# Opening normalization in halves, a split bias addition and moved GpSimd work in a decoder layer

## Chip, cores and metric

The kernel runs on one core of one Trainium2 chip. The metric is the device time of one execution in microseconds, as the median of several runs. The engines are called PE (TensorE matmuls), PEld (TensorE weight loads), DVE (VectorE), ACT (ScalarE), POOL (GpSimd) and SP (SyncE) in the rows.

## What is computed

The reference is one pre-norm decoder layer on x (16 batches of 128 tokens, 256 wide), with a context of 16 x 128 x 128. Cut to what matters:

```python
x = x + attn(layernorm(x), w_qkv, w_proj, b_proj)          # attention A: 16 heads of 64, fixed point
x = x + xattn(layernorm(x), ctx, Wq, Wk, Wv, Wo, bo)       # attention B: keys and values from the context
x = x + ffn(layernorm(x), wi, wo, lora_As, lora_Bs, top_k) # stage C: two experts with low-rank parts

def layernorm(x): return (x - mean(x)) / sqrt(var(x) + 1e-5)
def make_fxp(x):  return trunc(clip(x, -c, c) * 4096) / 4096   # c = 8 - 1/4096
# attention A: q, k, v, dots, softmax, output, projection + b_proj each go through make_fxp
```

## The kernel before

**Tiling.** The 16 batches are worked in G = 4 groups of GB = 4 batches (512 tokens, TOK). Attention A comes first for all groups, then attention B, then stage C. In an attention the heads are taken in NP = 8 pairs, and one pair is one slot, so a group of attention A is eight slots and the counter n = 8 g + s runs through all slots. A float32 product is made in three matmuls (split3, lines 579 to 581): each operand is held as a high and a low part, and the low part is the difference of the raw value and the rounded high part.

**Order of the work.** Each engine has its own program, written out by hand, with semaphores between them; nothing is scheduled by a planner. An engine works its program strictly in order, so that an instruction that waits holds up everything behind it on that engine. A DMA that an engine issues stands in that engine's program too. The attention of a pair runs LAG = 3 slots behind its scores.

**The opening.** SP and ACT load the four batches of the first group. PE runs filler matmuls on a cleared tile meanwhile (keep_busy, line 586, 20 of them into bank o_ps). DVE makes the statistics of each batch as it lands (norm_stats, line 1279), then the moments of all four (norm_moments, line 1296); POOL makes the reciprocal standard deviation of all four (inv_std: the epsilon step, line 349, then a power of -0.5, line 351); DVE normalizes the four batches (norm_apply, line 1303) and then makes the low part of the first weight block (line 1318). PE transposes each batch as it comes (line 753) and runs five more fillers; ACT copies the transposed halves to xnT_hi (line 1045), DVE makes xnT_lo (line 1323), and the first projection matmul of pair 0 follows (line 579). On POOL's queue three weight DMAs (load_high) come right behind inv_std.

**A slot of attention A.** PE: transposes of the weights of the pair three slots back, q block (a_block, bank a_ps[0]), k block (a_ps[1], which shares the bank pair with the attention's output), v rows (a_rows), the output projection (project_out, p running through the pairs), half of the attention, the scores (score_quarters, line 694), the other half. The k block of a slot waits for a_oi, the rounding of the attention's output in the slot before. DVE: rounding of q and k (to_int, line 1329), clipping of both (line 1334), rounding and clipping of v, the reciprocal of the row sums (a_recip, line 1389), the rounding of the scores (line 1449), of the attention's output (a_out, line 1379), the clipping of the scores (line 1351) and the low part of the output (a_out_low, line 1384). In slot 3 of groups 1 to 3 DVE also adds the bias to the projection of the group before (y_out, line 1396, two halves, both in front of the score rounding with the reciprocal between them). ACT: the signs that the rounding needs (sign_of, line 1050), the exponentials of the slot before in two halves of four (a_exp, line 1065), the signs of the scores (line 1110). In the first group, in slots below 3, the q block of the next pair is made early, and so are its sign and its rounding (early_q on DVE, behind the reciprocal). POOL: the attention weights as integers (a_weights, lines 357 and 362), low parts of weights, the rest of the residual addition.

**From A to B.** In slot 6 of the last group POOL splits the first context tile into high and low part (lines 408 to 410, needed by attention B's first k block), once its DMA has landed. In slot 7 PE transposes the next normalized x (normed_T, line 597), whose second half waits for the last rounding of v (a_ri). In slots 0 and 1 of attention B POOL adds the bias bo to x (b_add_bias, line 466), each time two batches, behind b_weights and a wait for b_olo, which is met at once in the first slots. The DMA for wd_hi stands behind the addition of slot 0. The first three slots of B also finish the last three pairs of attention A: DVE makes their a_out and a_out_low, and PE's projection (line 579 with wp) waits for it.

Of the kernel before, what the change touches and what calls it, by code (L numbers as in the profile page):

```python
# [20 lines left out]
GB = 4  # L21
G = B // GB
TOK = GB * NT
KD = D // P
NP = H // 2
# [29 lines left out]
def build(nc, x, ctxT, wqk, wv, wp, b_proj, wB, bo, wiT, wdT, lora_A, lora_AT, lora_BT, top_i, top_v, out):  # L55
# [113 lines left out]
    def sem(name):  # L169
        return nc.alloc_semaphore(name)  # L170
# [32 lines left out]
    ln_bn, ln_mv, ln_xn, ln_T, ln_hi, ln_lo = (sem(n) for n in ("ln_bn", "ln_mv", "ln_xn", "ln_T", "ln_hi", "ln_lo"))  # L203
    g_veps, ln_x0, w1_hi = sem("g_veps"), sem("ln_x0"), sem("w1_hi")
    c_rh, c_gh, c_hh, c_lh = sem("c_rh"), sem("c_gh"), sem("c_hh"), sem("c_lh")

# [7 lines left out]
    def wait(eng, s, value):  # L214

        if isinstance(value, int) and value <= 0:
            return
        eng.wait_ge(s, value)
# [28 lines left out]
    with nc.Block() as block:  # L247
# [63 lines left out]
        def _(pool):  # L311
# [15 lines left out]
            def make_low(kind, i):  # L327
# [4 lines left out]
                else:  # L332
# [9 lines left out]
            nc.gpsimd.affine_select(out=ident[:, :], in_=ident[:, :], compare_op=ALU.not_equal, fill=1.0,  # L342
                                    base=0, pattern=[[-1, P]], channel_multiplier=1).then_inc(g_const, 1)
            def inv_std(n, scaled=False):

                wait(pool, ln_mv, n + 1)
                nc.gpsimd.sem_inc(g_tick, 1)
                unit = (FIX * GROW) ** -2.0 if scaled else 1.0
                nc.gpsimd.tensor_scalar(veps[:, :], mv[:, :, 1], EPS, unit, ALU.add, ALU.mult).then_inc(g_veps, 1)  # L349
                wait(pool, g_veps, n + 1)  # L350
                nc.gpsimd.tensor_tensor(rstd[:, :], veps[:, :], mhalf[:, :], ALU.pow).then_inc(g_rstd, 1)
# [37 lines left out]
            def a_slot(g, s, first=False, last=False):  # L389
# [16 lines left out]
                if last and s == 6:  # L406
                    pool.wait_ge(ld_ctx, 16)
                    nc.gpsimd.tensor_copy(cT_hi[:, :], cT_raw[:, :]).then_inc(b_chi, 1)
                    pool.wait_ge(b_chi, 1)
                    minus_high(cT_lo, cT_raw, cT_hi, TOK).then_inc(b_clo, 1)  # L410
# [4 lines left out]

            inv_std(0, scaled=True)
            for part in LOW_ORDER[3:6]:
# [69 lines left out]
            def b_slot(g, s, first=False, merging=False):  # L487
# [5 lines left out]
                if not (first and s == 0):  # L493
                    b_weights(NP * g + s - 1, (s - 1) % 2)
                wait(pool, b_olo, NP * g + s - LAG + 1)
                if first and s == 3:
# [78 lines left out]
        def _(pe):  # L575
# [11 lines left out]

            keep_busy(20)
            pe.wait_ge(g_const, 4)
# [442 lines left out]
        def _(act):  # L1032
# [49 lines left out]
            def a_slot(g, s, first=False):  # L1082
# [14 lines left out]
                if first and s == 0:  # L1097
                    high_part(2)
                if not (first and s == 0):
                    a_exp(n - 1, (s - 1) % 2, 1)  # L1100
                if s == NP - 1:
                    xnT_high(g + 1)
                if first and s < LAG:
                    sign_of(g, 3 * s + 3)
# [168 lines left out]
        def _(dve):  # L1273
            V = nc.vector

            def norm_stats(n, g, batches=range(GB)):

                for b in batches:
                    i = V.bn_stats(bn_st[:, b, :], x_sb[:, bass.ds(g * GB + b, 1), :].rearrange("p a d -> p (a d)"))
                if GB - 1 in batches:  # L1280
                    i.then_inc(ln_bn, 1)

            def add_last_rows(b):
# [8 lines left out]

            def norm_moments():

                for b in range(GB):
                    i = V.bn_aggr(mv[:, b, :], bn_st[:, b, :])  # L1296
                i.then_inc(ln_mv, 1)

            def norm_apply(n, g, T_count, batches=range(GB)):
                wait(dve, T_count[0], T_count[1])  # L1300
                wait(dve, g_rstd, n + 1)
                for b in batches:
                    i = V.tensor_scalar(xn[:, b, :], x_sb[:, bass.ds(g * GB + b, 1), :].rearrange("p a d -> p (a d)"),
                                        mv[:, b, 0:1], rstd[:, b:b + 1], ALU.subtract, ALU.mult)
                    if isinstance(n, int) and n == 0:
                        i.then_inc(*((ln_xn, 1) if b == GB - 1 else (ln_x0, 1)))
                if GB - 1 in batches and not (isinstance(n, int) and n == 0):
                    i.then_inc(ln_xn, 1)

            for b in range(GB):  # L1310
                dve.wait_ge(ld_x0[b], 16)
                norm_stats(0, 0, (b,))
            dve.wait_ge(ln_bn, 1)
            norm_moments()
            norm_apply(0, 0, (ln_T, 0))
            dve.wait_ge(w0_hi, 1)
            raw, hi, lo = low_part("qk", 0)
            V.tensor_tensor(lo, raw, hi.bitcast(F32), ALU.subtract).then_inc(w0_lo, 1)

            def xnT_low(n):  # L1320
# [94 lines left out]
            def a_slot(g, s, first=False):  # L1415
# [18 lines left out]
                clipped(g, 3 * s + 2, v_rows(s), ri[:, s % 2, :].rearrange("p (a c) -> p a c", a=2), 1.0)  # L1434
                if not first and s == LAG:
                    y_out(g, (0,))
                if not (first and s == 0):
                    a_recip(n - 1, (s - 1) % 2)
                if not first and s == LAG:
                    y_out(g, (1,))  # L1440
                if s == NP - 1:
# [11 lines left out]
                if lagged:  # L1453
                    a_out_low(n - LAG)

            xnT_low(0)
# [248 lines left out]
```

## Time and profile before

| | us |
|---|---|
| median of 3 runs | 627.6 (627.53 to 627.72) |
| the profiled execution | 627.11 |
| its span, first to last instruction | 625.0 |
| granted TensorE clock over the span | 1.00 |
| busy: PE, PEld, DVE, ACT, POOL | 616.9, 546.0, 507.1, 429.0, 351.7 |

Attention A takes the span to about 270 us, attention B to about 520 us, stage C the rest. The columns of the views are named with the rows below. Times in the rows count from the start of the span.

### The profile page before, as it was taken

To read this page: it belongs to the slowest core of one execution; us is meant where nothing else is said; L and a number is where in the kernel's file an instruction comes from. 1 tells how busy PE (TensorE), PEld (TensorE's weight loads), DVE (VectorE), ACT (ScalarE), POOL (GpSimd) and SP (SyncE) were. 2 spreads that over 40 slices of the span, in tenths; PEclk is the share of its full clock that TensorE was granted. 3 is DMA by queue.
4 is the path that set the end of the run, shared out by engine and by line. 5 is a ranking of instruction groups with operands and counts; after the bars stand their busy time and mean duration, and the time that the engine had idled before them with its cause. 6 is when DMAs were issued, how large, how long until landed. Compare 5 with 4: busy or idle time off the path is not lost.

```text
span 625.0 us, 19913 instructions
## 1 busy us (share of the span) xinstructions
PE 616.9 (99%) x7317; PEld 546.0 (87%) x7317; DVE 507.1 (81%) x980; ACT 429.0 (69%) x1489; POOL 351.7 (56%) x742
## 2 busy tenths in 40 slices
PE   8999999999999999999999999999999999999998
PEld 5789888888889888888999899999989988889987
DVE  6898898988988899977787788767777759788776
ACT  4788888888888888886566777665667644434433
POOL 4899377856777476954688776557456533010100
PEclk9999999999999999999999999999999999999999
DMA  7945000000000000031100000000000000010011
GB/s 219 400 191 204 3 2 3 2 2 2 1 2 2 1 3 6 14 137 69 50 14 8 2 3 19 2 3 3 2 1 3 2 2 2 2 35 13 21 35 34
DMA packets 10037, 23.65 MB, mean 38 GB/s; under 512 B 1618, under 2 KB 6018, under 8 KB 9058
## 3 DMA queue, kind: packets, MB, share of 16 engines
q1 hardware_dynamic: 7794, 14.63, 6.8%
q0 software_dynamic: 1440, 7.08, 3.1%
q8 instruction: 57, 0.93, 0.6%
q10 hardware_dynamic: 720, 0.79, 0.4%
q14 instruction: 26, 0.21, 0.1%
HBM read 20.40 MB, written 2.10 MB: 36 GB/s over the span
## 4 chain that ended last, share of the span: by engine, by line
PE 91%; DVE 2%; issue 1%; ACT 1%; DVEq 0%; ACTq 0%
PE bank L579 14%; PE bank L580 14%; PE bank L581 14%; PE pair L651 10%; PE bank L694 9%; PE pair L579 7%; PE pair L580 6%; PE pair L581 6%; PE bank L827 5%; PE bank L639 2%; PE bank L597 2%; PE bank L969 1%; PE pair L969 1%; PE pair L857 0%; DVE oT_lo L1384 0%
## 5 line engine op out<-in xcount | busy, mean ns | idle before, releaser
L454 POOL TENSOR_SCALAR p_f<-e_sb,rsum 128x128 f32<-128x128 f32 x256 | 93.6, 389 | 38.9 <-DVE rsum L1562 38.3
L362 POOL TENSOR_SCALAR p_int<-e_sb,rsc 128x128 int16<-128x128 f32 x256 | 103.9, 430 | 6.3 <-issue 5.9
L1156 ACT ACTIVATE e_sb<-bank,neg_max 128x128 f32<-128x128 f32 x256 | 91.0, 380 | 0.1
L651 PE MATMUL pair<-aT_sb,v_sb 64*64 64x128 f32 x1920 | 77.0, 275 | 0.0
L1065 ACT ACTIVATE e_sb<-si 128x128 f32<-128x128 int16 x256 | 75.3, 302 | 0.8 <-DVE si L1351 0.8
L1508 DVE TENSOR_REDUCE neg_max<-bank 128x4 f32<-128x512 f32 x64 | 41.2, 685 | 33.9 <-PE bank L694 33.6
L694 PE MATMUL bank<-k_sb,q_sb 64*64 64x128 f32 x2048 | 67.7, 269 | 0.7 <-DVE k_sb L1334 0.6
L651 PEld LDWEIGHTS pair<-aT_sb,v_sb 64*64 64x64 f32 x1920 | 54.4, 132 | 8.3 <-issue 1.3
L694 PEld LDWEIGHTS bank<-k_sb,q_sb 64*64 64x64 f32 x2048 | 58.4, 133 | 2.3 <-DVE k_sb L1334 1.4
L1207 ACT COPY o_raw<-pair 128x512 f32<-128x512 f32 x29 | 17.0, 586 | 60.3 <-PE pair L651 60.3
L1449 DVE SCALAR_TENSOR_TENSOR si<-s_sgn,bank 128x512 int16<-128x512 bf16 x64 | 43.2, 680 | 18.6 <-ACT s_sgn L1110 18.4
L1110 ACT ACTIVATE s_sgn<-bank 128x512 bf16<-128x512 f32 x64 | 37.9, 598 | 28.0 <-PE bank L694 28.0
L1156 ACT ACTIVATION_READ_ACCUMULATOR e_sb<-bank,neg_max 128x1 f32 x256 | 56.0, 219 | 0.0
L1065 ACT ACTIVATION_READ_ACCUMULATOR e_sb<-si 128x1 f32 x256 | 49.6, 194 | 0.0
L1329 DVE SCALAR_TENSOR_TENSOR ri<-sgn,bank 128x512 int16<-128x512 bf16 x64 | 43.4, 678 | 2.4 <-ACT sgn L1050 1.5
L349 POOL TENSOR_SCALAR veps<-mv 128x4 f32<-128x4 f32 x12 | 3.3, 274 | 73.3 <-DVE mv L1296 73.2
L1256 ACT CAST oT_hi<-hid 128x512 fp32r<-128x512 f32 x30 | 18.6, 621 | 35.6 <-DVE hid L1635 35.6
L1521 DVE COPY aT_sb<-bank 128x512 f32<-128x512 f32 x61 | 39.4, 685 | 4.2 <-PE bank L827 4.0
L1050 ACT ACTIVATE sgn<-bank 128x512 bf16<-128x512 f32 x64 | 38.7, 604 | 4.9 <-PE bank L581 4.0
L357 POOL TENSOR_TENSOR rsc<-rsum,growth 128x8 f32<-128x8 f32 x32 | 6.5, 205 | 56.6 <-DVE rsum L1389 56.6
L579 PE MATMUL bank<-wp_hi,oT_lo 128*128 128x256 f32 x128 | 36.6, 286 | 0.7 <-DVE oT_lo L1384 0.5
L579 PE MATMUL bank<-wv_hi,xnT_lo 128*128 128x256 f32 x128 | 36.1, 282 | 0.8 <-ACT aT_sb L1055 0.8
(195 smaller groups left out, 2132.3 us busy)
## 6 DMA issues: line engine op xcount, KB each, us to landing
wB_raw<-in_wB SPq DMA_DIRECT2D x1, 3072.0 KB, 15.6
wB_hi<-in_wB POOLq DMA_DIRECT2D x1, 3072.0 KB, 11.1
wqk_raw<-in_wqk SPq DMA_DIRECT2D x8, 256.0 KB, 7.9
x_sb<-in_x SPq DMA_DIRECT2D x3, 512.0 KB, 16.1
out<-x_sb SPq DMA_DIRECT2D x6, 256.0 KB, 2.3
wqk_hi<-in_wqk POOLq DMA_DIRECT2D x5, 256.0 KB, 8.3
wp_raw<-in_wp SPq DMA_DIRECT2D x1, 1024.0 KB, 12.3
wp_hi<-in_wp POOLq DMA_DIRECT2D x1, 1024.0 KB, 8.5
```

What stands on the lines that cost most here:

```text
L362: i = nc.gpsimd.tensor_scalar(p_int[:, half, t, :], e_sb[:, half, t, :], rsc[:, half, t:t + 1], -0.5, ALU.mult, ALU.add)
L454: i = nc.gpsimd.tensor_scalar(p_f[:, half, t, :], e_sb[:, half, t, :], rsum[:, half, t:t + 1], 0.0, ALU.mult, ALU.add)
L579: pe.matmul(out_, wl, mh, start=first, stop=False, **kw)
L580: pe.matmul(out_, wh, ml, start=False, stop=False, **kw)
L581: return pe.matmul(out_, wh, mh, start=False, stop=last, **kw)
L651: last = pe.matmul(o_pair[hh * DH:(hh + 1) * DH, side, b * P:(b + 1) * P], v_sb[at, 2 * side + b, h0:h0 + DH], aT_sb[at, GB * hh + 2 * sid ...
L694: last = pe.matmul(s_ps[hh][rows * DH:(rows + 1) * DH, b * P:(b + 1) * P], q_sb[hh * DH:(hh + 1) * DH, s % 2, at:at + DH], k_sb[hh * DH:(h ...
L1065: last = nc.scalar.activation(e_sb[:, half, t, :], si[:, i, j * P:(j + 1) * P], ACT.Exp, scale=1.0 / FIX, accum_out=sums[:, t:t + 1])
L1156: last = nc.scalar.activation(e_sb[:, (s - 1) % 2, t, :], s_ps[hh][:, (t % 4) * P:(t % 4 + 1) * P], ACT.Exp, bias=neg_max[:, t:t + 1], sca ...
L1329: V.scalar_tensor_tensor(ri[:, m % 2, :], sgn[:, m % 2, :], -0.5, a_ps[m % 3][:, :], ALU.mult, ALU.add).then_inc(a_ri, 1)
L1449: V.scalar_tensor_tensor(si[:, i, :], s_sgn[:, i, :], -0.5, s_ps[i][:, :], ALU.mult, ALU.add).then_inc(a_si, 1)
L1508: V.tensor_reduce(neg_max[:, half], s_ps[hh][:, :].rearrange("p (a t) -> p a t", a=GB), AX, ALU.min).then_inc(b_mx, 1)
```

## The change

- **Opening.** The first group's normalization is worked in two halves. DVE takes the moments of batches 0 and 1 behind the third statistics, those of batches 2 and 3 behind the fourth; POOL (first_inv_std) does an epsilon step and a power for each half, two columns each; DVE normalizes batches 0 and 1, makes the low part of the first weight block, and normalizes batches 2 and 3. PE's first fillers are 13 instead of 20.
- **Signs.** In slots 1 and 2 of the first group ACT takes the sign of the next pair's q between the two halves of the exponentials instead of behind both.
- **Bias of attention A.** In slot 3 of groups 1 to 3 DVE's y_out of the first half stands behind the reciprocal, that of the second half at the end of the slot.
- **Context tile.** In slot 6 of the last group POOL waits for a_fx of 95 (the clipping of k in slot 7) before it splits the context tile.
- **Bias of attention B.** In the first three slots of B POOL waits for a_olo, the low part of attention A's output of that slot, counted from 30 on, before the additions.

The diff, with the declarations of the new semaphores left out:

```diff
@@ gpsimd
+            def first_inv_std():
+                for j in range(2):
+                    at = slice(2 * j, 2 * j + 2)
+                    pool.wait_ge((ln_m0, ln_mv)[j], 1)
+                    nc.gpsimd.tensor_scalar(veps[:, at], mv[:, at, 1], EPS, (FIX * GROW) ** -2.0, ALU.add,
+                                            ALU.mult).then_inc(g_v0, 1)
+                    pool.wait_ge(g_v0, j + 1)
+                    nc.gpsimd.tensor_tensor(rstd[:, at], veps[:, at], mhalf[:, at], ALU.pow).then_inc(g_r0, 1)
+                pool.wait_ge(g_r0, 2)
+                nc.gpsimd.sem_inc(g_veps, 1)
+                nc.gpsimd.sem_inc(g_rstd, 1)
...
                 if last and s == 6:
                     pool.wait_ge(ld_ctx, 16)
+                    wait(pool, a_fx, BLOCKS * G - 1)
                     nc.gpsimd.tensor_copy(cT_hi[:, :], cT_raw[:, :]).then_inc(b_chi, 1)
...
-            inv_std(0, scaled=True)
+            first_inv_std()
...
-                wait(pool, b_olo, NP * g + s - LAG + 1)
+                if first and s < LAG:
+                    pool.wait_ge(a_olo, NP * G + s - LAG + 1)
+                else:
+                    wait(pool, b_olo, NP * g + s - LAG + 1)
@@ tensor
-            keep_busy(20)
+            keep_busy(13)
@@ scalar, a_slot
                     high_part(2)
+                if first and 0 < s < LAG:
+                    sign_of(g, 3 * s + 3)
                 if not (first and s == 0):
                     a_exp(n - 1, (s - 1) % 2, 1)
                 if s == NP - 1:
                     xnT_high(g + 1)
-                if first and s < LAG:
+                if first and s == 0:
                     sign_of(g, 3 * s + 3)
@@ vector
+                elif isinstance(n, int) and n == 0 and 1 in batches:
+                    i.then_inc(ln_b0, 1)
...
-            def norm_moments():
-                for b in range(GB):
+            def norm_moments(batches=range(GB)):
+                for b in batches:
                     i = V.bn_aggr(mv[:, b, :], bn_st[:, b, :])
-                i.then_inc(ln_mv, 1)
+                i.then_inc(ln_mv if GB - 1 in batches else ln_m0, 1)
...
-                wait(dve, g_rstd, n + 1)
+                if isinstance(n, int) and n == 0:
+                    wait(dve, g_r0, 2 if GB - 1 in batches else 1)
+                else:
+                    wait(dve, g_rstd, n + 1)
...
                 norm_stats(0, 0, (b,))
+                if b == 2:
+                    dve.wait_ge(ln_b0, 1)
+                    norm_moments((0, 1))
             dve.wait_ge(ln_bn, 1)
-            norm_moments()
-            norm_apply(0, 0, (ln_T, 0))
+            norm_moments((2, 3))
+            norm_apply(0, 0, (ln_T, 0), (0, 1))
             dve.wait_ge(w0_hi, 1)
             raw, hi, lo = low_part("qk", 0)
             V.tensor_tensor(lo, raw, hi.bitcast(F32), ALU.subtract).then_inc(w0_lo, 1)
+            norm_apply(0, 0, (ln_T, 0), (2, 3))
@@ vector, a_slot
-                if not first and s == LAG:
-                    y_out(g, (0,))
                 if not (first and s == 0):
                     a_recip(n - 1, (s - 1) % 2)
                 if not first and s == LAG:
-                    y_out(g, (1,))
+                    y_out(g, (0,))
...
                 if lagged:
                     a_out_low(n - LAG)
+                if not first and s == LAG:
+                    y_out(g, (1,))
```

## Rows read from the trace of the kernel before

**Rows 1.** The page's busy line: us, share of the span, instructions.

```profile
PE 616.9 (99%) x7317; PEld 546.0 (87%) x7317; DVE 507.1 (81%) x980; ACT 429.0 (69%) x1489; POOL 351.7 (56%) x742
```

**Rows 2.** Stretch table: length, busy PE, PEld, DVE, ACT, POOL, granted clock, DMA.

```profile
290.00:500.00 210.00, 210.00 (x2867) 189.97 (x2866) 162.00 (x296) 141.19 (x570) 135.83 (x309) 1.00 0.03 8
```

**Rows 3.** Timeline of PE: start, us, line, operation, tiles; idle before and releaser.

```profile
1.31 5.93 PE L586 MATMUL pair<-s_sgn 128*128 128x512 bf16 x20 [1.31 <-POOL s_sgn L337]
...
10.49 0.47 PE L579 MATMUL bank<-xnT_hi,wqk_lo 128*128 128x512 f32 x1 [0.30 <-DVE xnT_lo L1323]
...
32.12 0.39 PE L579 MATMUL bank<-wv_hi,xnT_lo 128*128 128x256 f32 x1 [0.82 <-ACT aT_sb L1055]
32.34 0.28 PE L580 MATMUL bank<-wv_lo,xnT_hi 128*128 128x256 f32 x1
...
266.97 0.65 PE L597 MATMUL bank<-ident,xn 128*128 128x128 f32 x4 [0.27 <-DVE ri L1329]
...
280.57 0.39 PE L579 MATMUL bank<-wp_hi,oT_lo 128*128 128x256 f32 x1 [0.52 <-DVE oT_lo L1384]
```

**Rows 4.** Chain of waits in order of time, score matmuls: start, us, what.

```profile
167.53 0.87 PE bank L694 x32
176.01 0.87 PE bank L694 x32
...
234.01 0.87 PE bank L694 x32
242.40 0.87 PE bank L694 x32
250.57 0.87 PE bank L694 x32
```

**Rows 5.** Timeline of DVE and POOL, opening.

```profile
4.13 1.08 DVE L1279 BATCH_NORM_STATS2 bn_st<-x_sb 128x6 f32<-128x256 f32 x3 [0.19 <-DMA x_sb<-in_x]
5.25 0.38 DVE L1296 BATCH_NORM_AGGREGATE mv<-bn_st 128x2 f32<-128x6 f32 x4
...
6.11 1.03 POOL L351 TENSOR_TENSOR rstd<-veps,mhalf 128x4 f32<-128x4 f32 x1
...
7.18 1.43 DVE L1303 TENSOR_SCALAR xn<-x_sb,mv,rstd 128x256 f32<-128x256 f32 x4 [1.55 <-POOL rstd L351]
...
8.53 0.68 DVE L1318 TENSOR_TENSOR wqk_lo<-wqk_raw,wqk_hi 128x512 fp32r<-128x512 f32 x1
```

**Rows 6.** One line's instructions, the power: ns min/median/max, first and last start.

```profile
L351 POOL TENSOR_TENSOR rstd<-veps,mhalf x12: 1012/1036/1407, 6.1 to 578.8; 128x4 f32<-128x4 f32 x12
```

**Rows 7.** Timeline of PEld, the later fillers' weight loads.

```profile
4.27 2.47 PEld L586 LDWEIGHTS pair<-s_sgn 128*128 128x128 bf16 x12 [0.27 <-issue]
```

**Rows 8.** Timeline of ACT and DVE, slot 1 of the first group.

```profile
23.25 0.57 ACT L1050 ACTIVATE sgn<-bank 128x512 bf16<-128x512 f32 x1
...
23.38 0.20 DVE L1389 RECIPROCAL rsum<-sums 128x8 f32<-128x8 f32 x1 [0.78 <-ACT e_sb L1065]
23.91 0.69 DVE L1329 SCALAR_TENSOR_TENSOR ri<-sgn,bank 128x512 int16<-128x512 bf16 x1 [0.33 <-ACT sgn L1050]
```

**Rows 9.** Timeline of DVE, slot 3 of group 2.

```profile
168.96 0.64 DVE L1396 TENSOR_TENSOR raw_b<-bank,bias_a 128x512 f32<-128x512 f32 x1
```

**Rows 10.** Timeline of POOL and DVE, end of attention A.

```profile
264.41 1.62 POOL L323 TENSOR_TENSOR cT_lo<-cT_raw,cT_hi 128x256 fp32r<-128x256 f32 x2
...
265.36 0.96 DVE L1334 TENSOR_SCALAR k_sb<-ri 128x512 f32<-128x512 int16 x1
```

**Rows 11.** One line's instructions, the clipping: ns min/median/max.

```profile
L1334 DVE TENSOR_SCALAR k_sb<-ri x32: 406/420/965, 15.0 to 265.4; 128x512 f32<-128x512 int16 x32
```

**Rows 12.** Timeline of POOL and DVE, slot 1 of attention B.

```profile
278.52 1.45 POOL L466 TENSOR_TENSOR x_sb<-x_sb,bias_b 128x256 f32<-128x256 f32 x2
...
278.92 1.60 DVE L1384 TENSOR_TENSOR oT_lo<-oi,oT_hi 128x512 fp32r<-128x512 int16 x1 [0.76 <-ACT oT_hi L1080]
```

**Rows 13.** Instructions of one tile, oT_lo: ns min/median/max.

```profile
L1384 DVE TENSOR_TENSOR oT_lo<-oi,oT_hi x32: 676/693/1598, 39.7 to 293.8; 128x512 fp32r<-128x512 int16 x32
```

More of the change, by code:

```diff
@@ L204, in build @@
     g_veps, ln_x0, w1_hi = sem("g_veps"), sem("ln_x0"), sem("w1_hi")
+    ln_b0, ln_m0, g_v0, g_r0 = sem("ln_b0"), sem("ln_m0"), sem("g_v0"), sem("g_r0")
     c_rh, c_gh, c_hh, c_lh = sem("c_rh"), sem("c_gh"), sem("c_hh"), sem("c_lh")
```

## The prediction

> **What bounds the kernel now.** I began with the busy line of the page [rows 1]: TensorE is busy for 616.9 of the 625.0 us of the span, so all its idle time is 8.1 us, and no reordering of the other engines can win more than a part of that. A stretch table says where it is not to be sought: from 290 to 500 us TensorE is busy for 210.00 of 210.00 us [rows 2], so what it gains earlier moves this block forward and reaches the end, and so does what it loses. Then I read TensorE's own waits in the timeline [rows 3]: an idle stretch before the first projection matmul at 10.49 us, 0.82 us at 32.12, 0.27 at 266.97 (the transposes that end attention A) and 0.52 at 280.57 (the first slots of attention B). Last I took the starts of the score matmuls from the chain of waits, since a late start inside a slot shows there as a longer distance: a plain slot of attention A is 8.17 us (242.40 to 250.57), but 167.53 to 176.01 is 8.48 and 234.01 to 242.40 is 8.39 [rows 4]. These are the places that the change touches.
>
> The sum is made on the profiled execution, span 625.0, its own time 627.11; the median of the runs is 627.6, so 0.5 us more. I subtract the sum from the median.
>
> **Part by part.**
>
> *Normalization in halves.* Now all four statistics (three of them 1.08 us together) and all four moments (0.38) come first, the moments end at 5.63, and GpSimd's power starts at 6.11, 0.48 later, and takes 1.03; VectorE's four normalizing instructions end at 7.18 + 1.43 = 8.61, and the low part of the weights starts at 8.53 [rows 5]. The last of the four sets the end, as its transposes must be done before either half of xnT exists. After the change the first moments are ready one statistic (0.36) and half the moments (0.19) sooner, at 5.08, and the first power starts at 5.56. The unknown is a power of two columns instead of four: by half it would be 0.52, by a fixed cost 1.03. Nothing in the trace shows another width; I take 0.6, near the half, since a power worked element by element should follow the count, with something for the start. Then the first two normalizations run from 6.20 to 6.92, the low part (0.68) to 7.60, the last two to 8.32, less the 0.08 overlap that the row shows at each of two joints: 8.16. The second power ends about 7.1 and is covered by the low part. Gain 0.45 at most; I take 0.4. At the other end, two powers of 1.03 with some 0.3 between them for the second epsilon step (an estimate from the 0.48 ahead of the first) put the last two at 7.95 to 8.67, a loss of 0.1; and if the second is stretched to the 1.41 that the slowest of twelve took [rows 6], a loss of 0.45. The two extra GpSimd instructions and their waits lie in this chain. Behind the power in GpSimd's queue stand three weight DMAs (load_high); the last power ends between 7.1 and 8.3 us instead of 7.14, and what they bring belongs to pairs 3 and 4 and to the third part of v, used slots later.
>
> *13 fillers instead of 20.* The 20 ran from 1.31 to 7.24, the last twelve at 0.21 each [rows 3, 7]; seven fewer end near 5.8. With halves the first transposes could start near 6.6, but the last batch sets the end, so fillers up to 7.24 would not delay it. I cost this edit at nothing; the cover is the wait for the last batch. Its risk is the clock, a rival below.
>
> *Next queries' sign amid exponentials* (slots 1 and 2 of the first group). The sign at 23.25 takes 0.57 and is followed by VectorE's conversion of q at 23.91, which idled 0.33 for it [rows 8]. But VectorE is strictly in order, and the reciprocal stands ahead of that conversion; it waits for both halves of the exponentials (0.78 idle, start 23.38). With the sign between them the second half ends up to 0.57 later, the reciprocal starts near 23.9, and the conversion follows it near 24.0. ScalarE's total is the same. So I expect no gain and a loss of 0.1 (bounds 0 and 0.2 for two slots); the wait for a sign becomes one for sums.
>
> *Bias addition split.* In slot 3 of groups 1 to 3 both additions (0.64 the second [rows 9]) stand ahead of the score conversions and of the attention output's rounding (a_out). TensorE's k block of slot 4 waits for that rounding, as both use the pair banks. The excess over a plain slot is 0.31 and 0.22 us [rows 4], in groups 2 and 3. Put after everything of slot 3, the second addition takes 0.64 out of that chain, more than either stall. Queued behind it now are q and k of slot 4, at most 0.64 later, and the projection of slot 4, which overwrites the bank only behind three blocks of matmuls. Gain 0.53 (bounds 0.3 and 0.6: ScalarE's sign of the scores may end last next).
>
> *Context work behind VectorE's k.* GpSimd splits the first context tile from 264.41 on (1.62), and beside it VectorE's clipping of k takes 0.96 where the median is 0.42 [rows 10, 11]. The last v conversion follows, and the second transposes wait 0.27 for it [rows 3]. Behind a_fx of 95 the two GpSimd instructions start after k; q and k are then short, and up to 0.54 comes back. Gain between 0.27 and 0.54, I take 0.4. Queued behind the wait on GpSimd is the last slot's weight work, which has to wait for the reciprocal behind v anyway. The first context matmul comes only in the slot after, behind B's first q block.
>
> Here a rule is weighed. The row shows k slowed by 0.54, not by the whole 1.62 of its neighbour. The Trainium skill, SBUF — State Buffer, section "SBUF: two separate sides", says that the two engines share a port pair as an exclusive lock: the one that starts first holds it for the instruction and the other fully blocks. By it the moved work would block the clipping of v instead, for as long as a GpSimd instruction lasts; that is the second rival.
>
> *First bias of attention B.* The addition to x (two instructions, 1.45 from 278.52) runs beside oT_lo, which takes 1.60 instead of the median 0.69, from 278.92; TensorE is done with v at 280.05, and its projection starts at 280.57, idle 0.52 [rows 3, 12, 13]. With the wait for a_olo the addition can only start behind oT_lo, which then ends at 279.61, before TensorE is done with v. The gain is at least 0.52; the issue distance adds some, as a matmul's tail overlaps its successor, up to the 0.91 of the stretch. I take 0.65. Behind the wait stand the DMA for wd_hi, needed a whole group later, and b_weights of slot 0, whose sums VectorE makes only after its k and v copies; the addition has those copies as its time, and 279.6 + 1.45 = 281.1.
>
> Sum: 0.4 - 0.1 + 0.53 + 0.4 + 0.65 = 1.88, so 627.6 - 1.9 = 625.7 us.
>
> **Rivals.** About 0.2%, 1.25 us, is what a measurement of this kernel can tell from no change; the border is 626.35.
>
> 1. *The power has a fixed cost.* The opening then gives -0.1 to -0.45 instead of +0.4 [rows 5, 6]: sum 1.38 to 1.03, 626.2 to 626.6. For it: all twelve powers have the same width, so nothing excludes it. Against it: 1.03 us is much for four columns unless it grows with them.
>
> 2. *The moved GpSimd work meets other VectorE work.* If the clipping of v takes 0.54 more, as that of k did [rows 10], xnT_lo and with it the first slot of B come later and of the 0.4 some 0.1 is left; half of the bias of B (0.3) and 0.3 of the split stay: 0.4 - 0.1 + 0.3 + 0.1 + 0.3 = 1.0, 626.6. For it: both places show a stretched neighbour [rows 10, 12]. Against: what comes next on VectorE is no more on the chain.
>
> 3. *The clock falls in the pause: slower.* The first eight fillers took 2.96 us (1.31 to 4.27), 0.37 each, which belongs to the 1.2 GHz level (512 columns there are 0.43, the first ones overlap); from then on 0.21, which is 2.4 GHz [rows 3, 7]. Now TensorE pauses from about 5.8 to 6.6 and again before the third batch. If the clock falls there, the transposes (0.15, an estimate) and the five later fillers (5 x 0.22 = 1.1) take longer; the fillers ended 0.30 before the first block [rows 3], so it starts at 10.49 - 0.30 - 0.4 + 1.25 = 11.04, 0.55 later. With another 2.96 us at half rate 1.48 more are lost. Opening -2.03, sign -0.1, the rest +1.58: 0.55 slower, 628.2. It decides once the low level lasts more than 1.8 us of work past the first block. Against it: after the idle 0.82 at 32.12 the second matmul of 256 columns took 0.28 [rows 3], where the low level would need another 0.1 for its columns alone. The Trainium skill, TensorE: Matmul & The Clock Gate, section "Part 1: The HAM clock gate", says that the default is the throttled state, that activity releases it and that an idle stretch brings it back. By it a part-filled pause is no idle stretch, and the trace agrees as far as 0.82 us goes.
>
> 4. *The opening gives more.* The 0.82 at 32.12 hangs on GpSimd and ScalarE work that might start sooner: 0.8 more, 624.9.
>
> **How the numbers follow.** Forecast 0.62 (its own range 625.1 to 626.3), rival 1 0.14, rival 2 0.10, rival 3 0.08, rival 4 0.06. Faster by over 0.2%: 0.62 + 0.06 + 0.06 of rivals 1 and 2 = 0.74. Slower by over 0.2% needs rival 3 with 1.4 us more at half rate: 0.04. Within 0.2%: the rest, 0.22. The range goes from rival 4, 624.8, to the bad bounds of rivals 1 and 2, 627.0 (all lower bounds without rival 3 give -0.45 - 0.2 + 0.3 + 0.1 + 0.52 = 0.27, 627.3, seldom all at once).
>
> **What would show it.** In the changed profile: two powers of about 0.6 us each, and the first projection matmul near 10.1; all fillers after 4.3 at 0.21; the reciprocal near 23.5 and no idle time for the sign behind it; slots at 8.17 where 8.48 and 8.39 stand; the clipping of k at 0.42 and no wait before the second transposes; oT_lo at 0.69 and no wait before the projection. A power of 1.0 us, a v or xnT_lo on which TensorE waits, or matmuls at half rate past 5 us would make the prediction wrong.

## The result, and the profile after

| | before | changed |
|---|---|---|
| median of 6 runs each | 627.66 us (627.53 to 627.88) | 625.22 us (624.95 to 625.34) |
| the profiled execution | 627.11 | 625.15 |
| its span | 625.0 | 623.1 |

The ratio is 0.9963, 95% interval 0.9952 to 0.9973: faster by 2.44 us by the medians and by 1.9 by the spans of the two profiles.

The page's busy line of the changed kernel answers to [rows 1]:

```profile
PE 615.5 (99%) x7310; PEld 545.4 (88%) x7310; DVE 504.8 (81%) x980; ACT 428.5 (69%) x1489; POOL 349.8 (56%) x744
```

TensorE has 7.6 us of idle time in place of 8.1, and its busy time is 1.4 us less. The fillers, seven fewer, are 0.72 of that (5.93 to 5.21). Most of the rest is waiting that the rows count as busy time: slot 3 of group 3 shrinks from 8.39 to 8.16, and a stretch table has TensorE busy for all of it in both kernels. To see where the end moved, take the starts of the score matmuls of both profiles from the timeline and subtract; a difference that changes between two lines of this table was won or lost between them.

| score matmuls of | before | changed | difference |
|---|---|---|---|
| pair 0, group 0 | 16.24 | 15.86 | -0.38 |
| slot 3, group 0 | 34.51 | 34.11 | -0.40 |
| slot 3, group 2 | 167.35 | 167.02 | -0.33 |
| slot 4, group 2 | 175.83 | 175.16 | -0.67 |
| slot 3, group 3 | 233.83 | 233.21 | -0.62 |
| slot 4, group 3 | 242.22 | 241.37 | -0.85 |
| slot 7, group 3 | 268.04 | 266.70 | -1.34 |
| slot 0, attention B | 275.17 | 273.83 | -1.34 |
| slot 1, attention B | 282.69 | 280.90 | -1.79 |
| last of attention B | 501.76 | 499.88 | -1.88 |

So between these two profiles the opening gave 0.38, the signs nothing, the split bias 0.34 + 0.23, the context work 0.49 and the bias of attention B 0.45. The rest is drift of less than 0.1 in either direction.

The timeline of TensorE in the changed kernel answers to [rows 3]:

```profile
1.30 5.21 PE L604 MATMUL pair<-s_sgn 128*128 128x512 bf16 x13 [1.30 <-POOL s_sgn L338]
6.71 0.67 PE L771 MATMUL bank<-ident,xn 128*128 128x128 f32 x4 [0.19 <-DVE xn L1328]
7.96 0.76 PE L771 MATMUL bank<-ident,xn 128*128 128x128 f32 x4 [0.59 <-DVE xn L1328]
...
10.11 0.47 PE L597 MATMUL bank<-xnT_hi,wqk_lo 128*128 128x512 f32 x1 [0.30 <-DVE xnT_lo L1352]
...
31.74 0.39 PE L597 MATMUL bank<-wv_hi,xnT_lo 128*128 128x256 f32 x1 [0.84 <-ACT aT_sb L1073]
...
265.25 1.04 PE L615 MATMUL bank<-ident,xn 128*128 128x128 f32 x8
...
280.90 1.10 PE L712 MATMUL bank<-k_sb,q_sb 64*64 64x128 f32 x32 [0.16 <-ACT e_sb L1176]
```

Look at three things. The 13 fillers end at 6.51, so they took 0.40 each on average: most of them ran at the low level (0.43 each), which the forecast did not expect. The eight transposes at 265.25 stand in one row, where those of before were broken by a wait. And ahead of the second scores of attention B stands a wait that is new, for ScalarE's exponentials.

The timeline of VectorE, GpSimd and ScalarE in the opening answers to [rows 5]:

```profile
5.39 0.72 POOL L353 TENSOR_TENSOR rstd<-veps,mhalf 128x2 f32<-128x2 f32 x1
6.15 0.73 DVE L1328 TENSOR_SCALAR xn<-x_sb,mv,rstd 128x256 f32<-128x256 f32 x2 [0.52 <-POOL rstd L353]
6.24 0.62 ACT L1058 CAST wqk_hi<-wqk_raw 128x512 fp32r<-128x512 f32 x1 [2.82 <-DMA wqk_raw<-in_wqk]
6.47 0.70 POOL L353 TENSOR_TENSOR rstd<-veps,mhalf 128x2 f32<-128x2 f32 x1
6.89 0.69 DVE L1346 TENSOR_TENSOR wqk_lo<-wqk_raw,wqk_hi 128x512 fp32r<-128x512 f32 x1
7.50 0.73 DVE L1328 TENSOR_SCALAR xn<-x_sb,mv,rstd 128x256 f32<-128x256 f32 x2
```

A power of two columns takes 0.70 and 0.72, of four 1.03 [rows 5]. ScalarE's cast of the weights, which waits for their DMA, ends at 6.86, just as VectorE starts on their low part at 6.89.

The same view at the end of attention A answers to [rows 10], and in slot 1 of attention B to [rows 12]:

```profile
264.14 0.42 DVE L1363 TENSOR_SCALAR k_sb<-ri 128x512 f32<-128x512 int16 x1
264.71 0.61 POOL L423 CAST cT_hi<-cT_raw 128x512 fp32r<-128x512 f32 x1 [1.55 <-DVE k_sb L1363]
265.41 1.61 POOL L324 TENSOR_TENSOR cT_lo<-cT_raw,cT_hi 128x256 fp32r<-128x256 f32 x2
265.64 0.78 DVE L1363 TENSOR_SCALAR v_sb<-ri 128x512 f32<-128x512 int16 x1
...
277.57 0.69 DVE L1413 TENSOR_TENSOR oT_lo<-oi,oT_hi 128x512 fp32r<-128x512 int16 x1 [0.76 <-ACT oT_hi L1098]
278.18 0.68 DVE L1524 COPY k_sb<-pair 128x512 f32<-128x512 f32 x1
278.48 1.43 POOL L481 TENSOR_TENSOR x_sb<-x_sb,bias_b 128x256 f32<-128x256 f32 x2 [1.27 <-DVE oT_lo L1413]
278.82 0.69 DVE L1507 COPY v_sb<-bank 128x512 f32<-128x512 f32 x1
```

The clipping of k is back at 0.42 and oT_lo at 0.69. GpSimd's work now stretches the clipping of v (0.78), and TensorE does not wait for that.

### The profile page after: what moved, and what is told of

It is laid out like the page before. It is cut to its first block, busy times and chain, and to the rows that moved or that the text cites. A ratio compares the mean times of both kernels' runs of the same rounds, so it can differ in the third digit from the quotient of the medians.

```text
span 623.1 us, 19905 instructions
## 1 busy us (share of the span) xinstructions
PE 615.5 (99%) x7310; PEld 545.4 (88%) x7310; DVE 504.8 (81%) x980; ACT 428.5 (69%) x1489; POOL 349.8 (56%) x744
## 4 chain that ended last, share of the span: by engine, by line
PE 94%; ACT 2%; DVE 2%; issue 1%; DMA 0%; POOL 0%; SPq 0%; ACTq 0%; DVEq 0%
PE bank L597 15%; PE bank L598 15%; PE bank L599 15%; PE pair L669 10%; PE bank L712 9%; PE pair L597 7%; PE pair L598 7%; PE pair L599 7%; PE bank L845 5%; PE bank L657 3%; PE bank L615 2%; ACT e_sb L1083 1%; PE bank L987 1%; PE pair L987 1%; PE pair L875 0%
```

## Experiments

All kernels are edits of the changed one. The landing of the first input moves from profile to profile (first statistics between 3.39 and 3.94), so effects of a few tenths are read from distances inside a profile: from the first statistics to the first projection matmul, and from one score matmul to the next.

**One part taken back at a time.** The second half of the bias addition in front again:

```diff
+                if not first and s == LAG:
+                    y_out(g, (0,))
                 if not (first and s == 0):
                     a_recip(n - 1, (s - 1) % 2)
                 if not first and s == LAG:
-                    y_out(g, (0,))
+                    y_out(g, (1,))
...
-                if not first and s == LAG:
-                    y_out(g, (1,))
```

> The changed kernel with both halves of y_out put back ahead of the score rounding in slot 3. Theory (the second addition delays a_out, on which the k block of slot 4 waits): the score starts into slot 4 come back to 8.4 to 8.5 us in group 2 and 8.3 to 8.4 in group 3 (8.14 and 8.16 in the changed kernel), the span goes from 623.1 to 623.7. Rival (these stalls came from how far VectorE had drifted behind, and the position of the addition is not what removed them): the slots stay at 8.14 to 8.17 and the span at 623.1, give or take 0.15.

Measured: 626.04 us, ratio 0.9976 (0.9966 to 0.9986). The timeline of TensorE shows the long slot of group 2 again, 8.48 us:

```profile
167.44 1.05 PE L712 MATMUL bank<-k_sb,q_sb 64*64 64x128 f32 x32
...
175.92 1.05 PE L712 MATMUL bank<-k_sb,q_sb 64*64 64x128 f32 x32
```

In group 3 the distance is 8.21 against 8.16, so only 0.05 came back there. The split is worth 0.34 in group 2 for certain; the 0.23 of group 3 was not reproduced. The rounding of the attention's output, on which the k block of slot 4 waits, tells the two groups apart in the timeline of VectorE:

```profile
170.19 0.68 DVE L1408 SCALAR_TENSOR_TENSOR oi<-o_sgn,pair 128x512 int16<-128x512 bf16 x1
...
236.41 0.68 DVE L1408 SCALAR_TENSOR_TENSOR oi<-o_sgn,pair 128x512 int16<-128x512 bf16 x1
```

It starts 2.75 behind the scores of slot 3 in group 2 and 2.45 in group 3. In the changed kernel it is 2.42 in both, and before it was 2.76 and 2.65, so each long slot is long by about as much as this rounding is late. That is the forecast's chain; but VectorE came into the slot sooner in group 3 here (its rounding of v starts 0.53 ahead of the scores, 0.34 before), so the addition in front held little up. Why it came sooner, no run shows.

Without the context work's wait:

```diff
-                    wait(pool, a_fx, BLOCKS * G - 1)
```

> The changed kernel without the wait of GpSimd's context work for a_fx. Theory (the context work stretches the clipping of q and k and so delays the last rounding of v): the clipping of k takes 0.8 to 1.0 us again, the last slot of attention A 9.4 to 9.5 instead of 9.02, the span 623.6. Rival (the gain came with VectorE being earlier after the split bias addition): the slot stays within 0.1 of 9.02, the span at 623.1.

Measured: 625.97 us, 0.9978 (0.9968 to 0.9988). The timelines of VectorE and TensorE have both rows of before again:

```profile
264.88 0.96 DVE L1362 TENSOR_SCALAR k_sb<-ri 128x512 f32<-128x512 int16 x1
...
266.50 0.66 PE L614 MATMUL bank<-ident,xn 128*128 128x128 f32 x4 [0.23 <-DVE ri L1357]
```

The scores of slot 7 are 9.49 behind those of slot 6, 9.02 in the changed kernel: 0.47.

Without the bias' wait in the first slots of attention B:

```diff
-                if first and s < LAG:
-                    pool.wait_ge(a_olo, NP * G + s - LAG + 1)
-                else:
-                    wait(pool, b_olo, NP * g + s - LAG + 1)
+                wait(pool, b_olo, NP * g + s - LAG + 1)
```

> The changed kernel without the wait of GpSimd's bias addition for a_olo. Theory (the addition stretches oT_lo, which the projection waits for): oT_lo takes 1.5 to 1.6 us again and the score distance into slot 1 of attention B is 7.5 instead of 7.07, the span 623.5 to 623.6. Rival (the stretch comes from something that starts with the slot, not from the addition): oT_lo stays near 0.69 or the distance at 7.07.

Measured: 626.00 us, 0.9977 (0.9967 to 0.9986). In the timeline of VectorE two rows matter, one from attention B and one from the opening:

```profile
7.15 0.69 DVE L1343 TENSOR_TENSOR wqk_lo<-wqk_raw,wqk_hi 128x512 fp32r<-128x512 f32 x1 [0.38 <-ACT wqk_hi L1055]
...
278.06 1.60 DVE L1410 TENSOR_TENSOR oT_lo<-oi,oT_hi 128x512 fp32r<-128x512 int16 x1 [0.76 <-ACT oT_hi L1095]
```

oT_lo is at 1.60 again and the second scores are 7.52 behind the first (7.07 changed): 0.45. The first row is a hint for later: here the weights came late, and VectorE stood still for them with the second half of the normalization behind it.

The whole normalization at once, with 20 fillers:

```diff
-            first_inv_std()
+            inv_std(0, scaled=True)
...
-            keep_busy(13)
+            keep_busy(20)
...
-            norm_moments((2, 3))
-            norm_apply(0, 0, (ln_T, 0), (0, 1))
+            norm_moments()
+            norm_apply(0, 0, (ln_T, 0))
...
-            norm_apply(0, 0, (ln_T, 0), (2, 3))
```

> The changed kernel with the opening's normalization in one piece again and 20 fillers, everything else as changed. Theory (the opening is worth what the first projection matmul starts earlier, 0.38, and carries to the end): first projection matmul at 10.5 instead of 10.11, span 623.5. Rival (a later wait swallows the opening's gain): matmul at 10.5 and span 623.1, give or take 0.15.

Measured: 625.94 us, 0.9976 (0.9966 to 0.9986); 6.93 from the first statistics to the first projection matmul, 6.97 before, 6.62 in the changed kernel. In the nine profiles with the halves in the changed order this distance runs from 6.49 to 6.97, so the gain of the opening goes from nothing to 0.48.

The medians of these four kernels lie 0.72 to 0.82 above the changed kernel's 625.22, together 3.07, more than the whole change gave. Their profiles also have a later opening (first scores at 16.09 to 16.17, against 15.86) and more drift over the plain slots, and the changed kernel was not run beside them. So the price of a part is read from the distances and not from these medians.

**The early sign.** Does it gain nothing because the reciprocal stands in front of the conversion? Four kernels on one chip: the changed kernel again,

> The changed kernel once more, as the measure for the other runs beside it. From the first bn_stats to the first projection matmul 6.5 to 6.6 us, as in two of three profiles with that opening; 7.0 if the first weight block lands late, since its low part now stands between the two halves of the normalization. Score distances as in the first profile (8.14, 8.16, 9.02, 7.07 where the kernel before has 8.48, 8.39, 9.51, 7.52); span 623 to 623.4.

the sign behind all exponentials,

```diff
-                if first and 0 < s < LAG:
-                    sign_of(g, 3 * s + 3)
...
-                if first and s == 0:
+                if first and s < LAG:
                     sign_of(g, 3 * s + 3)
```

> The changed kernel with the next queries' sign behind all exponentials again in slots 1 and 2 of the first group. Theory (the reciprocal ahead of q's rounding waits for both halves, so the early sign gains nothing): the conversion of q of slot 2 starts 0 to 0.1 sooner against the first projection matmul than in the changed kernel, and the scores of slots 2 and 3 stand the same within 0.1. Rival (the early sign takes a wait off the chain of the opening): the scores of slots 2 and 3 come 0.2 to 0.5 later.

the early sign kept and the reciprocal put behind the conversion,

```diff
-                if not (first and s == 0):
+                if not (first and s < LAG):
                     a_recip(n - 1, (s - 1) % 2)
...
                     early_q(g, s + 1, n + 1)
+                if first and 0 < s < LAG:
+                    a_recip(n - 1, (s - 1) % 2)
```

> The changed kernel with VectorE's reciprocal behind the early conversion of the next q in slots 1 and 2 of the first group. Theory (the reciprocal's wait for the sums is what keeps the early sign from paying): the conversion starts about 1 us sooner, the scores of slot 2 come 0.3 to 0.6 and those of slot 3 0.3 to 1 sooner against the first projection matmul, span 622.3 to 622.8. Rival (ScalarE's signs of the scores and the weights on GpSimd bound these slots): scores within 0.15 of the changed kernel.

and both edits together.

> The reciprocal behind the early conversion as in the run beside it, but the sign behind all exponentials. Theory: now the conversion waits for the sign and the reciprocal for the conversion, so nothing is gained against the changed kernel and the reciprocal is 0.6 us later; scores within 0.15 of the changed kernel or up to 0.2 later. Rival (the order of the two on VectorE alone decides): the same gain as with the early sign.

| | median us | ratio to before | span of the profile | scores of pair 0 | slot 2 behind slot 1 | slot 3 behind slot 2 | slot 4 behind slot 3 |
|---|---|---|---|---|---|---|---|
| changed | 624.98 | 0.9959 (0.9945 to 0.9973) | 623.3 | 16.11 | 6.17 | 6.61 | 8.54 |
| sign late | 625.21 | 0.9964 (0.9952 to 0.9977) | 623.5 | 16.09 | 6.19 | 6.64 | 8.53 |
| reciprocal behind | 624.80 | 0.9956 (0.9939 to 0.9973) | 622.8 | 15.93 | 5.46 | 6.60 | 8.97 |
| both | 625.29 | 0.9964 (0.9952 to 0.9977) | 623.2 | 15.85 | 6.32 | 6.54 | 8.55 |

The early sign alone moves nothing: 0.02 and 0.03. In the changed kernel the timeline of VectorE shows why; it answers to [rows 8]:

```profile
23.48 0.20 DVE L1418 RECIPROCAL rsum<-sums 128x8 f32<-128x8 f32 x1 [1.26 <-ACT e_sb L1083]
23.60 0.68 DVE L1358 SCALAR_TENSOR_TENSOR ri<-sgn,bank 128x512 int16<-128x512 bf16 x1
```

The 0.33 that the conversion idled for its sign is gone, and the reciprocal in front of it idles 1.26 instead of 0.78. With the reciprocal behind, the same view has no idle time at all there:

```profile
22.45 0.69 DVE L1358 SCALAR_TENSOR_TENSOR ri<-sgn,bank 128x512 int16<-128x512 bf16 x1
23.17 0.70 DVE L1363 TENSOR_SCALAR q_sb<-ri 128x512 f32<-128x512 int16 x1
23.79 0.19 DVE L1418 RECIPROCAL rsum<-sums 128x8 f32<-128x8 f32 x1
```

Counted from the scores of pair 0 the conversion starts after 6.52 in place of 7.74 (from 16.11 to 23.85 in the table's first kernel). The scores of slot 2 come 0.71 sooner, slot 4 takes 0.43 back, and about 0.28 stays to the end. Without the early sign the reciprocal's new place gains nothing. Each edit needs the other.

**What ends next in attention B.** Two of the eight exponentials of the first pair left out, so that pair's output lacks them:

```diff
-                    for t in range(GB * hh, GB * hh + GB):
+                    for t in range(GB * hh, GB * hh + (2 if first and s == 1 and hh == 1 else GB)):
```

> The changed kernel with two of the eight exponentials of the first pair of attention B left out (slot 1 of B; the output of that pair is then not the reference's). Theory: behind the removed wait for oT_lo, ScalarE's exponentials of that pair end next (they still read the banks that the second scores write), and this wait took 0.2 to 0.3 of the 0.65 that the bias was to give. Then the second scores of B stand at 6.76 to 6.85 from the first (7.07 in the changed kernel, 7.52 before), no wait on e_sb stands ahead of them, and the span falls by about 0.25. Rival: the wait on e_sb is only the last of several that end together (the copies of q and k, VectorE): the distance stays at 7.0 to 7.1 and another tile is named.

Measured in one run: 625.01 us, span 622.8. The second scores of B in the timeline of TensorE, without a wait in front, 6.73 behind the first (7.07 changed):

```profile
274.03 1.05 PE L712 MATMUL bank<-k_sb,q_sb 64*64 64x128 f32 x32
...
280.76 1.05 PE L712 MATMUL bank<-k_sb,q_sb 64*64 64x128 f32 x32
```

So ScalarE's exponentials were next, and they cost 0.34. The last kernel of this section reaches the same 6.73 with nothing left out, by taking the copy of q off ScalarE.

**The fillers.** 4 instead of 13:

```diff
-            keep_busy(13)
+            keep_busy(4)
```

> The changed kernel with 4 fillers ahead of the first transposes in place of 13. In the changed kernel the fillers ran at 0.43 each, the low level, until 5.9 in one profile and until 3.9 in another of the same code. Theory: TensorE comes to its high level only after it has been kept busy; with 4 fillers (over at about 3.1) and an empty stretch behind them the transposes and the first projection blocks run at the low level, 0.43 and more for 512 columns of bf16 and 0.6 to 0.8 for a projection matmul that took 0.39, and the first scores come 0.5 to 2 later than in the changed kernel, measured from the first statistics. Rival: the level rises by itself or the five later fillers lift it in time; every matmul from the first projection on at 0.39 to 0.47, and the first scores within 0.2.

Measured in one run: 626.55 us, span 624.4. The timeline of TensorE:

```profile
1.30 1.89 PE L604 MATMUL pair<-s_sgn 128*128 128x512 bf16 x4 [1.30 <-POOL s_sgn L338]
6.71 2.35 PE L771 MATMUL bank<-ident,xn 128*128 128x128 f32 x8 [3.52 <-DVE xn L1328]
8.86 2.34 PE L604 MATMUL pair<-s_sgn 128*128 128x512 bf16 x5
10.63 0.99 PE L597 MATMUL bank<-xnT_hi,wqk_lo 128*128 128x512 f32 x1
11.42 0.63 PE L598 MATMUL bank<-xnT_lo,wqk_hi 128*128 128x512 f32 x1
```

The first four fillers ran at the low level (0.43 apart), and after an idle stretch of 3.52 us so did everything up to the third projection matmul: five fillers took 2.34 (1.24 changed), and the first scores came at 17.27, 1.41 later. In the second profile of the changed kernel, where the last of the 13 fillers ran at the high level, that level outlasted idle stretches of 1.10 and 0.87 us. Whether the longer pause or the fewer fillers did it, this run does not tell apart.

**The low part of the weights last.** Behind both halves of the normalization:

```diff
             norm_apply(0, 0, (ln_T, 0), (0, 1))
+            norm_apply(0, 0, (ln_T, 0), (2, 3))
             dve.wait_ge(w0_hi, 1)
...
-            norm_apply(0, 0, (ln_T, 0), (2, 3))
```

> The changed kernel with the low part of the first weights behind both halves of the normalization on VectorE, not between them. Theory: the low part between the halves holds the second half up by its own 0.6 to 0.7 and ties it to the landing of the weights; behind both, the second half waits only for the second power. From the first statistics to the first projection matmul 6.2 to 6.4 (6.62 in the changed kernel), idle time of 0.2 to 0.4 on rstd ahead of the second half, none on wqk_hi there, span 0.2 to 0.4 lower, 622.8 or so. Rival: the low part then ends last itself or the second power does: 6.5 to 6.7 and the same span.

Measured: 624.81 us, 0.9960 (0.9945 to 0.9975), span 622.7. The timeline of VectorE:

```profile
6.14 0.74 DVE L1328 TENSOR_SCALAR xn<-x_sb,mv,rstd 128x256 f32<-128x256 f32 x2 [0.52 <-POOL rstd L353]
7.20 0.73 DVE L1328 TENSOR_SCALAR xn<-x_sb,mv,rstd 128x256 f32<-128x256 f32 x2 [0.32 <-POOL rstd L353]
7.85 0.68 DVE L1347 TENSOR_TENSOR wqk_lo<-wqk_raw,wqk_hi 128x512 fp32r<-128x512 f32 x1
```

6.33 from the first statistics to the first projection matmul, 0.29 less than in the changed kernel; the second half now waits for the second power alone. The medians do not tell the two kernels apart (625.22 and 624.98 for the changed one); the distance does.

**Three edits together**: this one, the reciprocal behind the conversion, and the copy of q in slot 1 of attention B on VectorE:

```diff
-                    nc.scalar.activation(q_sb[:, s % 2, :], (a_ps[0] if opens_b(g, s) else q_ps)[:, :], ACT.Copy,
-                                         scale=-DH ** -0.5).then_inc(b_q, 1)
+                    if not (first and s == 1):
+                        nc.scalar.activation(q_sb[:, s % 2, :], (a_ps[0] if opens_b(g, s) else q_ps)[:, :], ACT.Copy,
+                                             scale=-DH ** -0.5).then_inc(b_q, 1)
...
+                if first and s == 1:
+                    wait(dve, a_S, 2 * (NP * G + s) - 2)
+                    wait(dve, b_blk, BLOCKS * g + 3 * s + 1)
+                    V.tensor_scalar(q_sb[:, s % 2, :], a_ps[0][:, :], -DH ** -0.5, 0.0, ALU.mult,
+                                    ALU.add).then_inc(b_q, 1)
```

> The changed kernel with three edits: the low part of the weights behind both halves; VectorE's reciprocal behind the next queries' conversion in slots 1 and 2; in slot 1 of attention B the copy of q on VectorE, so that ScalarE's exponentials end 0.5 sooner. Theory: the gains add: 0.3 in the opening, 0.25 to 0.45 behind the signs, 0.2 to 0.3 in slot 1 of B. Span 622.1 to 622.5, median 624.0 to 624.4, 0.9945 of the kernel before. Rival: a later wait takes back what the opening and the signs give (slot 4 already took back 0.4 of 0.9): span 622.6 to 623.0 and no more than 0.2 below the run with the reciprocal behind alone.

Measured: 624.77 us (624.16 to 625.26), 0.9958 (0.9945 to 0.9972). Spans have a median of 622.1, against 623.2 of the changed kernel's first six runs and 625.3 of before. So the gains add inside the span (opening 6.30, slot 2 5.46, slot 1 of B 6.73, and slot 4 takes its part back again, 8.98). But what lies around the span is 2.26 to 2.77 us here (median 2.74) and 1.87 to 2.21 in all the others, which eats 0.6 of it. Why, no run shows; it stays open, and this kernel is no faster than the one before it.

## Why the prediction was right, and where not

**Opening, +0.4: measured 0.38, partly by luck.** Of it 0.03 is input that landed sooner (first statistics at 3.49, not 3.52). The powers cost 0.72 and 0.70, not 0.6. The second is covered, as foreseen; the 0.12 of the first was made good by its start, 1.90 behind the first statistics where the forecast has 2.04. What had no price was the landing of the weights, whose low part now stands in front of the second half of the normalization: "the low part (0.68) to 7.60" took them to be there. They are a second bound. In this profile the two bounds met, as the cast ends at 6.86 and VectorE is free at 6.88. In six profiles with this order the first projection matmul starts 3.87 us after ScalarE's cast of the weights starts (6.24 and 10.11, 6.52 and 10.39, 6.25 and 10.12 among them); in the three others the input landed late or the cast early, and it starts 6.49 to 6.55 after the first statistics. Against 6.97 before, the halves give the forecast's "0.45 at most" only if the weights are early; in the second profile of the changed kernel the distance was 6.91 and almost nothing was left. Taking the low part out of the middle removed that bound, as the experiment with the low part last shows.

**Fillers, 0: the cost was right, the working not.** They were to end near 5.8, "all fillers after 4.3 at 0.21". The weight loads of the changed kernel in the timeline answer to [rows 7]:

```profile
5.12 0.15 PEld L604 LDWEIGHTS pair<-s_sgn 128*128 128x128 bf16 x1 [0.28 <-issue]
5.54 0.15 PEld L604 LDWEIGHTS pair<-s_sgn 128*128 128x128 bf16 x1 [0.28 <-issue]
5.92 0.10 PEld L604 LDWEIGHTS pair<-s_sgn 128*128 128x128 bf16 x1 [0.23 <-issue]
```

0.42 apart, and 0.38 the last: the low level almost to the end. In the second profile of the same kernel the spacing fell at 3.84. One row of one profile had been taken for a fixed time. The prediction named matmuls at half rate past 5 us as a sign that it is wrong; they came, but among the fillers alone, and cost nothing here. The cover held with 0.19 us to spare in one profile and with none in the last experiment (fillers to 6.92, transposes at 6.76). Seven more at 0.21 there would have ended near 8.4; the first four transposes (0.67) would have followed, and the last four, which start at 7.73, would have come some 1.3 us later, an estimate. So fewer fillers belong to the halves.

**Sign, -0.1: measured 0.** The mechanism was as told (a wait for a sign became one for sums), its price 0.1 too high.

**Split bias, +0.53: measured 0.57** in the two profiles, of which 0.39 came back when it was undone.

**Context, +0.4: measured 0.49, 0.47 undone.** The second rival was that the moved work holds the clipping of v up, and TensorE with it. The clipping of v did take 0.78 beside cT_lo, 0.35 above its median of 0.43, but TensorE did not wait for it. One tile's instructions give the size of the neighbour's two halves in the changed kernel (ns min/median/max, first and last start):

```profile
L324 POOL TENSOR_TENSOR cT_lo<-cT_raw,cT_hi x2: 735/827/919, 265.4 to 266.1; 128x256 fp32r<-128x256 f32 x2
```

When v starts at 265.64, the first half has 0.50 left (265.41 + 0.735), and v is stretched by 0.35. When k of before starts at 265.36 [rows 10], the second half has 0.67 left (264.41 + 1.62), and k is stretched by 0.54. The Trainium skill, SBUF — State Buffer, section "SBUF: two separate sides", lets the later of the two wait for the end of the other's instruction, where VectorE's operation runs in a two-port mode or has two inputs in SBUF; both stretches agree with such a wait to within 0.15, though no row tells in which mode the clipping runs. The prediction's "not by the whole 1.62" took two instructions for one.

**Bias of B, +0.65: measured 0.45. This step failed in size**, below its own bound ("at least 0.52"). The wait on oT_lo went as foreseen, and without the next bound the gain would have been 7.52 - 6.73 = 0.79, inside "up to the 0.91". But the part named only what is queued on GpSimd. It did not ask what else the second scores wait for: ScalarE's exponentials of the first pair, which read the banks that these scores write. They take 0.34 back.

**Sum, 1.88: 1.9 in the profiles**, partly by luck, since errors of both signs met (+0.09, +0.04, +0.1 and -0.2). By the medians it is 2.44. The profiled execution of before lies 0.55 below its median (627.11 against 627.66), that of the changed kernel near its own (625.15 against 625.22), so a sum read from the one and subtracted from the other was 0.5 short. In which part of the kernel those 0.5 lie, no second profile of before shows.

**Rivals.** The power has neither a fixed cost nor a proportional one, and the opening did not lose. No other VectorE work held the end up. The 0.82 at 32.12 is still there (0.84), so the opening gave no more by that way. The clock did not fall in the pause at 13 fillers. What the low level costs is real, 1.41 with 4 fillers, but there it had not risen before the pause, so no run here shows a fall. In three profiles all 13 fillers ran at 0.43, and the five later ones still at 0.21 to 0.22. The Trainium skill, TensorE: Matmul & The Clock Gate, section "Part 1: The HAM clock gate", says that throttled is the default and activity releases it; the rows of the run with 4 fillers agree.

## What to carry to other kernels

When a wait is taken out, list everything that the waiting instruction needs and what ends next, not only what is queued behind the new wait: here ScalarE's exponentials took back 0.34 of 0.79. An input made earlier gains nothing while an instruction in front of its user, on the same in-order engine, waits for something else; move both or neither. And when work is slipped between two halves, its own input becomes a bound of the second half.

## What the hardware showed that was not expected

- The moment at which TensorE's spacing fell from 0.43 to 0.21 was 3.84 us in one profile of the changed kernel and about 5.9 in another, with the same fillers from 1.30 on. The stretch table does not show it:

```profile
2.00:4.00 2.00, 2.00 (x6) 0.76 (x5) 0.43 (x1) 1.28 (x1) 0.01 (x1) 1.00 0.87 281
```

  The granted clock (the third number from the end) is 1.00 here, where the weight loads are 0.43 apart. In such a stretch the spacing is to be read, not that column.
- GpSimd's power took 1.03 us for 128x4 and 0.70 to 0.72 for 128x2: about 0.4 at the start and 0.16 a column, worked out from these two widths alone.
- Beside GpSimd's bias addition oT_lo, which reads two tiles in SBUF, took 1.60, but the copies of k and v out of PSUM took 0.68 and 0.69.
